# Letting the four columns run innermost in the products of a Winograd-style second convolution

## The chip, the cores and the metric

The kernel runs on all 8 cores of one Trainium2 chip; each core computes two of the 16 images. The metric is the device time of the slowest core in microseconds (us), as the median over runs. A profiled execution has its own time, which stands beside the others.

## The reference

Only what matters here is kept. Layer 0 is a truncated Hartley transform with channel mixing on 20 x 20 modes and a Gaussian blur over all four axes; its output is zero in the image columns 33 to 95. Layer 1 is two 3x3 convolutions with batch norms, PReLUs and a residual:

```
x = _L0_conv_ref(x, L0_conv_w1)                    # 16 x 64 x 128 x 128, float32
out = _bn(x, bn0...); out = _conv3x3(out, w1); out = _bn(out, bn1...); out = _prelu(out, prelu1_a)
out = _conv3x3(out, w2); out = _bn(out, bn2...); out = out + x
return _prelu(out, prelu2_a)
```

## The kernel before

The first 200 us load the input over DMA, transform and mix it. After that layer 1 runs on the nonzero columns alone. Pairs of neighbouring image columns lie across the 128 partitions (2 columns x 64 channels), and an image has 9 groups (`G`) of 4 column pairs `e` each; with two images per core there are 18 groups. The rows `h` (128 of them) lie along the free dimension.

The second convolution works along `h` with the two-outputs-from-four-products scheme: `v_f` holds, for each column pair, four sequences `m` of 64 values (sums and differences of neighbouring rows). ACT rounds it into `v_hi`, and DVE makes the rest `v_lo`; both are float32r tiles `[128, 14, 4, 64]`, so the 64 `h` of one (column, m) are side by side and the next column is 256 elements (1024 bytes) further.

TensorE (PE) computes per group 4 `m` x 2 weight positions `t` x 3 terms (`w_hi*v_hi`, `w_hi*v_lo`, `w_lo*v_hi`), which is 24 matmuls of 256 columns, all from line 1162 in `conv2`. `m` 0 and 3 go to one PSUM bank (`A_BANK`, one of three), `m` 1 and 2 to `B_BANK`. On top of the A bank come the residual's matmuls (line 1187, the helper loop over `turn`): `yt` times `rowfun`, 4 columns of 128 rows. A turn holds three columns, so a group takes them as 3+1, 2+2 or 1+3; two or three go together as three float32r matmuls, and a single one as a float32 matmul, which is two PE instructions.

Behind PE, per group: ACT copies the B bank to `m12` (L626); POOL makes sum and difference `pq` (L392, L393); DVE adds `pq` to the A bank and writes `y2` (L875, `sum2`); DVE makes `y3`, the PReLU (L885, `final_sum`); then four copies scatter `y3` into `obuf`, the image rows of the result, three on ACT (L602) and one on DVE (L891), both from `column_pieces`. In the middle group the pieces are halved. `obuf` is `[128, B, C, N]` with the image columns innermost, so consecutive rows `h` are 128 elements (512 bytes) apart. When all columns of an image are there, POOL fills the constant middle (L461) and SP and ACT store.

In front of PE in the same loop: the transposes of `z` (L1124), the lift of rows (L1148), ACT's `neg1` (L596), DVE's PReLU (L842), POOL's and DVE's `v_f` (L382, L384, L850), `hi` on ACT (L615), `lo` on DVE (L857). During the groups of image 0, PE also runs the first convolution of image 1 (L1112) and its inverse transform (L1078). Everything is ordered by hand: each engine's program is written out group by group, with semaphores between engines and no scheduler. The addition `y` in a profile row stands for `y2` and `y3`, `m` for `m12`.

Before, the order inside every PSUM bank, `m12`, `pq`, `y2` and `y3` is column pair outermost and row innermost (`e`, half `s`, `h`).

Of the kernel before, what the change touches and what calls it, by code (L numbers as in the profile page):

```python
# [6 lines left out]
ALU = mybir.AluOpType  # L7
F32 = mybir.dt.float32
F32R = mybir.dt.float32r
# [3 lines left out]
CORES, IMAGES, C, N, K = 8, 16, 64, 128, 20  # L13
# [5 lines left out]
NP = 2 * (K + 1)  # L19
# [56 lines left out]
G = 9  # L76
# [9 lines left out]
A_BANK, B_BANK, Z1_BANK, TURN_BANK = (0, 1, 2), 3, 4, 5  # L86
# [36 lines left out]
def conv_seq_kernel(nc, x, wmix, wconv, pcol, prow, fwd, f2tab, cblur, ytab, lift, rowfun, ident, out):  # L123
    with ExitStack() as ctx:
# [3 lines left out]
        def sb(name, shape, dt=F32, stack=ctx):  # L128
            return stack.enter_context(nc.sbuf_tensor(name, shape, dt))

        bank = ctx.enter_context(nc.psum_tensor("bank", [128, 8, 512], F32))
# [3 lines left out]
        ident_sb = sb("ident_sb", [128, 128])  # L135
        ytab_sb = sb("ytab_sb", [128, YTAB])
        lift_sb = sb("lift_sb", [3 * NP, N])
        rowfun_sb = sb("rowfun_sb", [3 * NP, 3, N])
        rowfun_hi = sb("rowfun_hi", [3 * NP, 3, N], F32R)
        rowfun_lo = sb("rowfun_lo", [3 * NP, 3, N], F32R)  # L140
        pcol_sb = sb("pcol_sb", [128, 14])
        coef = sb("coef", [128, 20])

# [6 lines left out]
        first = ExitStack()  # L150
# [27 lines left out]
        yt = sb("yt", [3 * NP, NO // 3, 128])  # L178
        yt_hi = sb("yt_hi", [3 * NP, NO // 3, 128], F32R)
        yt_lo = sb("yt_lo", [3 * NP, NO // 3, 128], F32R)  # L180
# [2 lines left out]
        v_f = sb("v_f", [128, AR, 4, 4, N // 2])  # L183
        v_hi = sb("v_hi", [128, VS + 2, 4, N // 2], F32R)
        v_lo = sb("v_lo", [128, VS + 2, 4, N // 2], F32R)
        m12 = sb("m12", [128, 4, 2, N // 2])
        pq = sb("pq", [128, 4, 2, N // 2])
        y2 = sb("y2", [128, 2, 512])
        y3 = sb("y3", [128, 2, 512])
        obuf = sb("obuf", [128, B, C, N])  # L190
# [68 lines left out]
        pq_ready = sem("pq_ready")  # L259
# [10 lines left out]
        SH0, B1, B2, C1, S0, SIGN2 = (coef[:, i:i + 1] for i in (1, 2, 3, 4, 9, 18))  # L270
# [35 lines left out]
        def column_pieces(n, pieces):  # L306

            b, g = n // G, n % G
            e = 4 * g + 1
            for e0, ne in [(e, 4)] if g != 4 else [(e, 1), (e + 2, 2)]:  # L310
                w0 = 2 * e0 + 92 if e0 < EPAD else 2 * (e0 - EPAD - 1)
                q = (e0 - e) * N
                for half, par in pieces:
                    src = y3[par * C:(par + 1) * C, n % 2, q:q + ne * N].rearrange(
                        "p (e h) -> p e h", e=ne)[:, :, half * 64:half * 64 + 64]
                    dst = obuf[half * C:(half + 1) * C, b, :, w0 + par:w0 + par + 2 * ne - 1:2]
                    yield dst.rearrange("p h e -> p e h"), src, SIGN2[par * C:(par + 1) * C]

        def store_rows(engine, b, t, rows):

# [46 lines left out]
        def _(pool):  # L367
# [19 lines left out]
            def sums_and_differences(g):  # L387

                pool.wait_ge(m12_out, g + 1)
                if g > 0:  # L390
                    pool.wait_ge(y2_ready, g)
                pool.tensor_tensor(pq[:, :, 0], m12[:, :, 0], m12[:, :, 1], ALU.add)  # L392
                pool.tensor_tensor(pq[:, :, 1], m12[:, :, 0], m12[:, :, 1], ALU.subtract).then_inc(pq_ready, 1)  # L393

            pool.wait_ge(zeroed, 1)
            pool_steps = [0]
# [78 lines left out]
        def _(act):  # L475
# [32 lines left out]
            for k in range(KH // 2):  # L508

                act.wait_ge(mix_full, k + 1)  # L510
                for p in range(2):
                    rows = slice(p * C, (p + 1) * C)
                    src = flat[rows, 2 * k * MIX_ROW:(2 * k + 2) * MIX_ROW].rearrange("q (i n) -> q i n", i=2)
                    src = src[:, :, 0:KH * MG].rearrange("q i (j m) -> q i j m", m=MG)
# [105 lines left out]
            def step(b, g, more):  # L620
                if g >= 0:
                    act.wait_ge(m12_full, G * b + g + 1)
                    if G * b + g > 0:

                        act.wait_ge(pq_ready, G * b + g)
                    act.activation(m12[:, :, :, :], bank[:, B_BANK, :].rearrange("p (e s h) -> p e s h", e=4, s=2),  # L626
                                   ACT.Copy).then_inc(m12_out, 1)
                if g + LA < more:
                    neg_lift(b, g + LA)
                if g + LA + 1 < more:  # L630
                    zt_evac(b, g + LA + 1)
                if G * b + g > 0 and g >= 0:
                    columns(G * b + g - 1)
                if g > 0 and (g + 2) % 3 == 0 and g + 2 < more:
                    repeat_lo(G * b + g + 2)
                if 0 <= g + HI < more:
                    if g >= 0:

                        act.wait_ge(conv_full, G * b + g + 1)
# [42 lines left out]
        def _(dve):  # L682
# [186 lines left out]
            def sum2(b, g):  # L869

                dve.wait_ge(pq_ready, G * b + g + 1)
                dve.wait_ge(conv_full, G * b + g + 1)
                if G * b + g >= 2:
                    dve.wait_ge(y3_ready, G * b + g - 1)
                dve.tensor_tensor(y2[:, (G * b + g) % 2].rearrange("p (e h s) -> p e s h", e=4, s=2), pq[:, :, :, :],  # L875
                                  bank[:, A_BANK[g % 3], :].rearrange("p (e s h) -> p e s h", e=4, s=2),
                                  ALU.add).then_inc(y2_ready, 1)

            def final_sum(b, g):
# [79 lines left out]
        def _(pe):  # L959
# [190 lines left out]
                last.then_inc(z1_full, 1)  # L1150

            def conv2(b, g, more, part):
                halves = {m: bank[:, bk, :].rearrange("p (e s h) -> p e s h", e=4, s=2)[:, :, s]
                          for m, bk, s in ((0, A_BANK[g % 3], 0), (3, A_BANK[g % 3], 1), (1, B_BANK, 0), (2, B_BANK, 1))}

                def products(ms, t):


                    at = 4 * (g % 3) + t
                    for m in ms:  # L1160
                        for k, (w, v) in enumerate(((w_hi[1], v_hi), (w_hi[1], v_lo), (w_lo[1], v_hi))):
                            last = pe.matmul(halves[m], w[:, 2 * m + t, :], v[:, at:at + 4, m, :],  # L1162
                                             start=t == 0 and k == 0 and m == ms[0],
                                             stop=t == 1 and k == 2 and m == 2)
                    return last

                if part == 1:
                    if G * b + g >= 3:
                        pe.wait_ge(y2_ready, G * b + g - 2)
                    for t in range(2):  # L1170
                        products((0, 3), t)
                    if g % 3 == 0:
                        if b < B - 1 or g == 0:
                            pe.wait_ge(yt_lo_ready, 3 * b + g // 3 + 1)
                        else:
                            pe.wait_ge(yt_lo_by_pool, g // 3)
                    if G * b + g == 0:
                        pe.wait_ge(rowfun_split, 1)

                    first, end = 4 * g, 4 * g + 4  # L1180
                    for turn in range(first // 3, (end + 2) // 3):
                        n0, n1 = max(first, 3 * turn), min(end, 3 * turn + 3)
                        dst = bank[:, A_BANK[g % 3], (n0 - first) * N:(n1 - first) * N]

                        terms = [(yt, rowfun_sb)] if n1 - n0 == 1 else [(yt_hi, rowfun_hi), (yt_lo, rowfun_hi), (yt_hi, rowfun_lo)]
                        for k, (v, fun) in enumerate(terms):
                            last = pe.matmul(dst, v[:, turn, :], fun[:, n0 - 3 * turn:n1 - 3 * turn, :].rearrange("p e h -> p (e h)"),  # L1187
                                             start=False, stop=n1 == end and k == len(terms) - 1)
                    last.then_inc(conv_full, 1)
                    return  # L1190
                pe.wait_ge(v_lo_ready, G * b + g + 1)
                if G * b + g > 0:
                    pe.wait_ge(m12_out, G * b + g)
                products((1, 2), 0)

# [44 lines left out]
def tables():  # L1240
# [17 lines left out]
    k = np.arange(K)  # L1258
# [18 lines left out]
    for q in range(3):  # L1277

        rowfun[q, :, q] = np.concatenate([funs[:, 0::2], funs[:, 1::2]], 1)
    rowfun = rowfun.reshape(3 * NP, 3, N)  # L1280
    keep = ((pos < WLO) | (pos >= WHI)).astype(np.float64)
    scale = 0.5 / (N * N)
    rc, rs = rc * keep[:, None] * scale, rs * keep[:, None] * scale
# [76 lines left out]
```

## Time and profile before

| | |
|---|---|
| median of 3 runs | 341.54 us (341.32 to 342.0) |
| the profiled execution, whole | 339.72 us |
| its span on the slowest core (core 7) | 338.1 us |
| the spans of the eight cores | 335.5 to 338.1 us |
| busy in the span, PE / DVE / ACT / POOL | 293.2 / 240.9 / 213.9 / 112.0 us |

The span is from the first to the last instruction of a core. A busy time counts the modelled duration of each matmul, and neighbouring matmuls overlap, so PE's pace is read from the starts of consecutive matmuls and not from their lengths. Rows of a group give the count of its instructions and the mean duration of one.

### The profile page before, as it was taken

Reading aid. Unit: us, or ns where it says so; the run is one execution under the profiler, and the core shown is the slowest. Engines: PE = TensorE matmul, PEld = TensorE weight load, DVE = VectorE, ACT = ScalarE, POOL = GpSimd, SP = SyncE. Lnnn points to the kernel's source line nnn. Section 1 sums busy time; section 2 is a strip of 40 time slices with the busy share of each in tenths; the row PEclk is TensorE's granted clock in tenths of the full one; section 3 lists DMA queues with packets and bytes.
Section 4 is the critical chain, followed back from the end, with each engine's and each line's share of the span. In section 5 each row is a group of like instructions: output and inputs, shape, how many; then the busy total and the mean of one; then the engine's idle time right before and its main releaser. Section 6 shows DMA issues by size and latency. Waiting matters only on the chain.

```text
span 338.1 us, 6915 instructions; the slowest of 8 cores (335.5 to 338.1 us)
## 1 busy us (share of the span) xinstructions
PE 293.2 (87%) x2322; PEld 280.8 (83%) x2322; DVE 240.9 (71%) x350; ACT 213.9 (63%) x318; POOL 112.0 (33%) x124
## 2 busy tenths in 40 slices
PE   0799998999998999999997999999999999968500
PEld 0799988998998989899987898999999998958500
DVE  0578887887897888656475248998886887979600
ACT  2667766767767767111126469799998998857610
POOL 8000000000000000031883038466465469997500
PEclk9999999999999999999999799999999999997955
DMA  5999999999999999997000000000000026650078
GB/s 140 330 337 334 334 336 342 320 319 344 336 330 346 333 319 320 337 329 258 3 2 2 1 0 2 2 0 4 0 2 0 3 46 159 172 126 0 3 189 307
DMA packets 13546, 59.70 MB, mean 177 GB/s; under 512 B 1740, under 2 KB 2504, under 8 KB 12488
## 3 DMA queue, kind: packets, MB, share of 16 engines
q1 hardware_dynamic: 13192, 57.16, 52.4%
q10 hardware_dynamic: 320, 2.10, 1.8%
q8 instruction: 20, 0.33, 0.4%
q14 instruction: 14, 0.11, 0.1%
HBM read 50.87 MB, written 8.39 MB: 175 GB/s over the span
## 4 chain that ended last, share of the span: by engine, by line
PE 36%; DMA 33%; DVE 7%; POOL 7%; ACT 6%; issue 5%; SPq 0%; POOLq 0%; DVEq 0%; ACTq 0%
DMA ring<-in_x_dram 33%; PE bank L1162 8%; PE bank L1112 7%; PE bank L1030 7%; PE bank L1148 3%; PE bank L1013 3%; DVE x_lo L745 3%; ACT x_hi L492 3%; PE bank L1078 3%; PE bank L1187 2%; POOL v_f L384 2%; ACT obuf L602 1%; PE bank L1124 1%; POOL v_f L382 1%; POOL pq L392 1%
## 5 line engine op out<-in xcount | busy, mean ns | idle before, releaser
L745 DVE TENSOR_TENSOR x_lo<-ring,x_hi 128x1280 fp32r<-128x1280 f32 (+1 forms) x65 | 95.0, 1467 | 17.7 <-ACT x_hi L492 17.0
L492 ACT ACTIVATE x_hi<-ring 128x1280 fp32r<-128x1280 f32 (+1 forms) x65 | 81.7, 1259 | 39.8 <-DMA ring<-in_x_dram 39.3
L993 PE MATMUL bank<-x_hi,fwd_split 128*80 128x256 f32 x640 | 86.2, 285 | 15.4 <-ACT x_hi L492 15.2
L993 PEld LDWEIGHTS bank<-x_hi,fwd_split 128*80 128x80 f32 x640 | 77.5, 151 | 19.6 <-issue 19.5
L298 POOL TENSOR_TENSOR xx<-hbuf 64x40 f32<-64x40 f32 (+1 forms) x8 | 2.7, 337 | 141.2 <-ACT hbuf L502 138.3
L1162 PE MATMUL bank<-v_hi,w_hi 128*128 128x256 f32 x144 | 43.0, 298 | 6.3 <-DVE v_lo L857 3.4
L602 ACT ACTIVATE obuf<-y,coef 64x256 f32<-64x256 f32 (+2 forms) x59 | 41.3, 700 | 8.1 <-DVE y L885 7.6
L999 PE MATMUL bank<-x_lo,fwd_split 128*80 128x256 f32 x320 | 44.5, 285 | 0.0
L1162 PE MATMUL bank<-v_hi,w_lo 128*128 128x256 f32 x144 | 41.0, 285 | 0.0
L1162 PE MATMUL bank<-v_lo,w_hi 128*128 128x256 f32 x144 | 40.8, 284 | 0.0
L999 PEld LDWEIGHTS bank<-x_lo,fwd_split 128*80 128x80 f32 x320 | 37.6, 149 | 0.0
L1162 PEld LDWEIGHTS bank<-v_hi,w_hi 128*128 128x128 f32 x144 | 27.7, 193 | 7.6 <-issue 7.3
L382 POOL TENSOR_TENSOR v_f<-act_f 128x512 f32<-128x512 f32 x18 | 22.3, 1240 | 25.2 <-DVE act_f L842 25.2
L1162 PEld LDWEIGHTS bank<-v_lo,w_hi 128*128 128x128 f32 x144 | 27.9, 193 | 0.3
L392 POOL TENSOR_TENSOR pq<-m 128x256 f32<-128x256 f32 x18 | 19.0, 1055 | 27.1 <-ACT m L626 26.6
L1162 PEld LDWEIGHTS bank<-v_hi,w_lo 128*128 128x128 f32 x144 | 27.7, 192 | 0.0
L857 DVE TENSOR_TENSOR v_lo<-v_f,v_hi 128x1024 fp32r<-128x1024 f32 x18 | 26.0, 1443 | 1.4 <-ACT v_hi L615 1.0
L842 DVE SCALAR_TENSOR_TENSOR act_f<-neg,coef,bank 128x512 f32<-128x512 f32 x18 | 13.4, 743 | 15.4 <-ACT neg L596 15.3
L1030 PE MATMUL bank<-xx,ring 128*128 128x112 f32 x200 | 22.5, 275 | 0.0
L1030 PEld LDWEIGHTS bank<-xx,ring 128*128 128x128 f32 x200 | 22.4, 192 | 0.0
L735 DVE COPY tbuf<-bank 128x160 f32<-128x160 f32 x32 | 14.4, 449 | 10.0 <-PE bank L973 10.0
L615 ACT ACTIVATE v_hi<-v_f 128x1024 fp32r<-128x1024 f32 x18 | 19.0, 1057 | 2.2 <-PE bank L1187 1.6
(128 smaller groups left out, 505.6 us busy)
## 6 DMA issues: line engine op xcount, KB each, us to landing
ring<-in_x_dram SPq DMA_DIRECT2D x63, 640.0 KB, 16.8
ring<-in_wmix_dram SPq DMA_DIRECT2D x10, 640.0 KB, 19.0
out_dram<-obuf SPq DMA_DIRECT2D x12, 512.0 KB, 5.7
out_dram<-obuf ACTq DMA_DIRECT2D x4, 512.0 KB, 10.9
w_f<-in_wconv_dram SPq DMA_DIRECT2D x1, 768.0 KB
f_sb<-in_f2tab_dram SPq DMA_DIRECT2D x1, 487.0 KB, 17.3
ring<-in_x_dram SPq DMA_DIRECT2D x1, 384.0 KB, 15.9
prow_sb<-in_prow_dram SPq DMA_DIRECT2D x1, 320.0 KB, 16.5
```

What stands on the lines that cost most here:

```text
L382: pool.tensor_tensor(v[:, :, 0:4:3, :], a[:, :, 0:N].rearrange("p e (h s) -> p e s h", s=2), a[:, :, 2:2 + N].rearrange("p e (h s) -> p e ...
L392: pool.tensor_tensor(pq[:, :, 0], m12[:, :, 0], m12[:, :, 1], ALU.add)
L492: act.activation(x_hi[:, n % 2, part], ring[:, n % XR, part], ACT.Copy).then_inc(x_hi_ready, 1)
L602: last = act.activation(dst, src, ACT.Copy, scale=sign)
L615: last = act.activation(v_hi[:, at:at + 4], v_f[:, (G * b + j) % AR], ACT.Copy)
L745: dve.tensor_tensor(x_lo[:, n % 2, part], ring[:, n % XR, part], x_hi[:, n % 2, part].bitcast(F32), ALU.subtract).then_inc(x_lo_ready, 1)
L857: last = dve.tensor_tensor(v_lo[:, at:at + 4], v_f[:, n % AR], v_hi[:, at:at + 4].bitcast(F32), ALU.subtract)
L993: pe.matmul(full, fwd_split[:, t, i * NF:i * NF + BF], x_hi[:, n % 2, i * XW:(i + 1) * XW], start=i + t == 0, stop=False)
L999: last = pe.matmul(full, fwd_split[:, 0, i * NF:i * NF + BF], x_lo[:, n % 2, i * XW:(i + 1) * XW], start=False, stop=i == BI - 1)
L1030: last = pe.matmul(flat[:, at:at + MIX_WIDE], ring[:, n % XR, m * 128:(m + 1) * 128], xx[cut][:, x_at:x_at + MIX_WIDE], start=True, stop=True)
L1112: last = pe.matmul(bank[:, z_bank(b, n), 0:12 * NP], w[:, 2 * kh + t, :], v[:, 12 * k + t:12 * k + t + 12, :], start=m == 0, stop=m == len ...
L1162: last = pe.matmul(halves[m], w[:, 2 * m + t, :], v[:, at:at + 4, m, :], start=t == 0 and k == 0 and m == ms[0], stop=t == 1 and k == 2 an ...
```

## The change

Inside the banks and behind them, the four columns become the innermost dimension: a bank holds `(s, h, e)` in place of `(e, s, h)`. `v_hi` and `v_lo` stay as they are, so the products now read their 256 columns with `e` innermost: four elements that are 1024 bytes apart, then one element on in `h` and again. Their output in PSUM is 256 elements in a row. `rowfun` is stored with its three columns innermost, and its matmuls read two of three (float32r) or one of three (float32) and write two or one of four neighbouring elements; three columns together are now one pair and one single.

```diff
-        rowfun_sb = sb("rowfun_sb", [3 * NP, 3, N])
+        rowfun_sb = sb("rowfun_sb", [3 * NP, N, 3])
...
-        m12 = sb("m12", [128, 4, 2, N // 2])
-        pq = sb("pq", [128, 4, 2, N // 2])
+        m12 = sb("m12", [128, 2, 2 * N])
+        pq = sb("pq", [128, 2, 2 * N])
...
-                    src = y3[par * C:(par + 1) * C, n % 2, q:q + ne * N].rearrange(
-                        "p (e h) -> p e h", e=ne)[:, :, half * 64:half * 64 + 64]
+                    src = y3[par * C:(par + 1) * C, n % 2].rearrange(
+                        "p (h e) -> p h e", e=4)[:, half * 64:half * 64 + 64, e0 - e:e0 - e + ne]
                     dst = obuf[half * C:(half + 1) * C, b, :, w0 + par:w0 + par + 2 * ne - 1:2]
-                    yield dst.rearrange("p h e -> p e h"), src, SIGN2[par * C:(par + 1) * C]
+                    yield dst, src, SIGN2[par * C:(par + 1) * C]
...
-                dve.tensor_tensor(y2[:, (G * b + g) % 2].rearrange("p (e h s) -> p e s h", e=4, s=2), pq[:, :, :, :],
-                                  bank[:, A_BANK[g % 3], :].rearrange("p (e s h) -> p e s h", e=4, s=2),
+                dve.tensor_tensor(y2[:, (G * b + g) % 2].rearrange("p (h s e) -> p s h e", s=2, e=4),
+                                  pq[:, :, :].rearrange("p s (h e) -> p s h e", e=4),
+                                  bank[:, A_BANK[g % 3], :].rearrange("p (s h e) -> p s h e", s=2, e=4),
...
-                            last = pe.matmul(halves[m], w[:, 2 * m + t, :], v[:, at:at + 4, m, :],
+                            last = pe.matmul(halves[m], w[:, 2 * m + t, :], v[:, at:at + 4, m, :].rearrange("p e h -> p h e"),
...
-                        terms = [(yt, rowfun_sb)] if n1 - n0 == 1 else [(yt_hi, rowfun_hi), (yt_lo, rowfun_hi), (yt_hi, rowfun_lo)]
-                        for k, (v, fun) in enumerate(terms):
-                            last = pe.matmul(dst, v[:, turn, :], fun[:, n0 - 3 * turn:n1 - 3 * turn, :].rearrange("p e h -> p (e h)"),
-                                             start=False, stop=n1 == end and k == len(terms) - 1)
+                        for n in range(n0, n1):
+                            if (n - first) % 2 == 0 and n + 2 <= n1:
+                                for v, fun in ((yt_hi, rowfun_hi), (yt_lo, rowfun_hi), (yt_hi, rowfun_lo)):
+                                    last = pe.matmul(rows[:, :, n - first:n - first + 2], v[:, turn, :],
+                                                     fun[:, :, n - 3 * turn:n - 3 * turn + 2],
+                                                     start=False, stop=n + 2 == end and fun is rowfun_lo)
+                            elif (n - first) % 2 == 0 or n == n0:
+                                last = pe.matmul(rows[:, :, n - first:n - first + 1], yt[:, turn, :],
+                                                 rowfun_sb[:, :, n - 3 * turn:n - 3 * turn + 1],
+                                                 start=False, stop=n + 1 == end)
```

No instruction changes its place; what changes is the shape of what stands there. On PE, at the end of group 0 of image 0, the last products and the residual's matmuls stood like this (the shape is that of the output, `128x4x64` being four separate runs of 64):

```order
L1162 MATMUL bank<-v_hi,w_hi 128x4x64
L1162 MATMUL bank<-v_lo,w_hi 128x4x64
L1162 MATMUL bank<-v_hi,w_lo 128x4x64
L1187 MATMUL bank<-rowfun_hi,yt_hi 128x384
L1187 MATMUL bank<-rowfun_hi,yt_lo 128x384
L1187 MATMUL bank<-rowfun_lo,yt_hi 128x384
L1187 MATMUL bank<-rowfun_sb,yt 128x128
```

And now at the same place:

```order
L1162 MATMUL bank<-v_hi,w_hi 128x256
L1162 MATMUL bank<-v_lo,w_hi 128x256
L1162 MATMUL bank<-v_hi,w_lo 128x256
L1189 MATMUL bank<-rowfun_hi,yt_hi 128x128x2
L1189 MATMUL bank<-rowfun_hi,yt_lo 128x128x2
L1189 MATMUL bank<-rowfun_lo,yt_hi 128x128x2
L1193 MATMUL bank<-rowfun_sb,yt 128x128 x2
```

The products' outputs became one run, the three residual matmuls of 384 columns became 256 columns in 128 pairs, and one more single column was added.

On ACT, in step 1 of image 0, the scatter into `obuf` stood among its neighbours like this:

```order
L626 ACTIVATE m<-bank 128x512
L596 ACTIVATE neg<-bank 128x512
L587 ACTIVATE zt<-bank 126x512
L602 ACTIVATE obuf<-y,coef 64x4x64 x3
L609 ACTIVATE v_lo<-v_lo 128x256
L615 ACTIVATE v_hi<-v_f 128x1024
```

Now:

```order
L625 ACTIVATE m<-bank 128x512
L595 ACTIVATE neg<-bank 128x512
L586 ACTIVATE zt<-bank 126x512
L601 ACTIVATE obuf<-y,coef 64x64x4 x3
L608 ACTIVATE v_lo<-v_lo 128x256
L614 ACTIVATE v_hi<-v_f 128x1024
```

The three pieces hold the same 256 elements per partition, written as 64 rows of four in place of four columns of 64; DVE's piece (L891) changes in the same way.

## Rows read from the trace of the kernel before

**Rows 1.** The page: busy time, share of the span and instructions of the five engines.

```profile
PE 293.2 (87%) x2322; PEld 280.8 (83%) x2322; DVE 240.9 (71%) x350; ACT 213.9 (63%) x318; POOL 112.0 (33%) x124
```

**Rows 2.** Stages: window, its length, busy (count) of PE, PEld, DVE, ACT, POOL; clock, DMA.

```profile
213.50:268.76 55.26, 55.11 (x423) 52.82 (x422) 47.03 (x65) 51.06 (x91) 31.10 (x34) 1.00 0.01 1
268.76:317.74 48.98, 42.95 (x331) 41.51 (x329) 42.72 (x49) 39.01 (x62) 39.66 (x38) 0.97 0.36 87
...
305.80:308.90 3.10, 3.10 (x16) 3.10 (x16) 2.81 (x5) 2.74 (x5) 2.21 (x3) 0.50 0.00 0
```

**Rows 3.** The chain that ended last, in image 0: start, length, engine, line, count.

```profile
236.54 1.42 PE bank L1162 x12
237.95 0.89 PE bank L1148 x8
```

**Rows 4.** The same chain in image 1.

```profile
272.80 0.65 ACT obuf L602
...
305.14 1.31 DVE obuf L891 x2
...
310.97 1.03 DVE obuf L891
...
321.69 0.72 ACT obuf L602
```

**Rows 5.** PE and what it waited for, 205 to 323 us: total, times, longest.

```profile
PE bank L1162 <- DVE v_lo L857: 3.4, 4, 2.1
...
PE bank L1162 <- ACT v_lo L609: 2.9, 2, 2.2
```

**Rows 6.** One of the three product groups by line and shape: busy, mean ns.

```profile
L1162 PE MATMUL bank<-v_hi,w_lo 128*128 128x256 f32 x144 | 41.0, 285 | 0.0
```

**Rows 7.** Groups by line and shape: accesses that jump, on ACT and DVE.

```profile
L602 ACT ACTIVATE obuf<-y,coef 64x256 f32<-64x256 f32 x47 | 35.6, 758 | 5.9 <-DVE y L885 5.5
...
L602 ACT ACTIVATE obuf<-y,coef 64x128 f32<-64x128 f32 x6 | 3.3, 544 | 0.1
...
L819 DVE TENSOR_SCALAR yr<-bank,coef 128x476 f32<-128x476 f32 x2 | 2.2, 1102 | 0.0
...
L821 DVE TENSOR_SCALAR yr<-bank,coef 128x408 f32<-128x408 f32 x1 | 1.0, 982 | 2.7 <-ACT u L540 2.7
...
L782 DVE TENSOR_TENSOR mixed<-bank,diff 64x40 f32<-64x40 f32 x18 | 3.9, 218 | 0.2
...
L782 DVE TENSOR_TENSOR mixed<-bank,diff 64x20 f32<-64x20 f32 x4 | 0.7, 182 | 0.1
```

**Rows 8.** Groups by line and shape: accesses in one run, or two elements apart.

```profile
L615 ACT ACTIVATE v_hi<-v_f 128x1024 fp32r<-128x1024 f32 x17 | 18.0, 1057 | 2.2 <-PE bank L1187 1.6 <-POOL v_f L384 0.3
...
L617 ACT ACTIVATE v_hi<-v_f 128x256 fp32r<-128x256 f32 x5 | 2.0, 402 | 0.0
...
L831 DVE TENSOR_TENSOR u_lo<-u,u_hi 128x504 fp32r<-128x504 f32 x2 | 1.4, 678 | 0.9 <-ACT u_hi L563 0.9
...
L875 DVE TENSOR_TENSOR y<-pq,bank 128x512 f32<-128x512 f32 x18 | 12.4, 688 | 8.0 <-POOL pq L393 4.8 <-PE bank L1187 2.6 <-issue 0.3
```

**Rows 9.** PE in order of time, image 1: start, length; 15 products lie between.

```profile
305.73 0.42 PE L1162 MATMUL bank<-v_hi,w_hi 128*128 128x256 f32 x1
...
308.94 0.38 PE L1187 MATMUL bank<-rowfun_hi,yt_hi 126*128 126x384 f32 x1
```

**Rows 10.** The residual's matmuls in order of time, image 1.

```profile
290.34 0.34 PE L1187 MATMUL bank<-rowfun_hi,yt_hi 126*128 126x384 f32 x1
290.52 0.33 PE L1187 MATMUL bank<-rowfun_hi,yt_lo 126*128 126x384 f32 x1
...
295.56 0.28 PE L1187 MATMUL bank<-rowfun_hi,yt_hi 126*128 126x256 f32 x1
295.68 0.28 PE L1187 MATMUL bank<-rowfun_hi,yt_lo 126*128 126x256 f32 x1
```

**Rows 11.** DVE's last `sum2` in order of time, with its wait.

```profile
319.18 0.69 DVE L875 TENSOR_TENSOR y<-pq,bank 128x512 f32<-128x512 f32 x1 [1.41 <-POOL pq L393]
```

More of the change, by code:

```diff
@@ L137, in conv_seq_kernel @@
         lift_sb = sb("lift_sb", [3 * NP, N])
-        rowfun_sb = sb("rowfun_sb", [3 * NP, 3, N])
-        rowfun_hi = sb("rowfun_hi", [3 * NP, 3, N], F32R)
-        rowfun_lo = sb("rowfun_lo", [3 * NP, 3, N], F32R)
+        rowfun_sb = sb("rowfun_sb", [3 * NP, N, 3])
+        rowfun_hi = sb("rowfun_hi", [3 * NP, N, 3], F32R)
+        rowfun_lo = sb("rowfun_lo", [3 * NP, N, 3], F32R)
         pcol_sb = sb("pcol_sb", [128, 14])
@@ L311, in column_pieces @@
                 w0 = 2 * e0 + 92 if e0 < EPAD else 2 * (e0 - EPAD - 1)
-                q = (e0 - e) * N
                 for half, par in pieces:
-                    src = y3[par * C:(par + 1) * C, n % 2, q:q + ne * N].rearrange(
-                        "p (e h) -> p e h", e=ne)[:, :, half * 64:half * 64 + 64]
+                    src = y3[par * C:(par + 1) * C, n % 2].rearrange(
+                        "p (h e) -> p h e", e=4)[:, half * 64:half * 64 + 64, e0 - e:e0 - e + ne]
                     dst = obuf[half * C:(half + 1) * C, b, :, w0 + par:w0 + par + 2 * ne - 1:2]
-                    yield dst.rearrange("p h e -> p e h"), src, SIGN2[par * C:(par + 1) * C]
+                    yield dst, src, SIGN2[par * C:(par + 1) * C]
         def store_rows(engine, b, t, rows):
@@ L391, in sums_and_differences @@
                     pool.wait_ge(y2_ready, g)
-                pool.tensor_tensor(pq[:, :, 0], m12[:, :, 0], m12[:, :, 1], ALU.add)
-                pool.tensor_tensor(pq[:, :, 1], m12[:, :, 0], m12[:, :, 1], ALU.subtract).then_inc(pq_ready, 1)
+                pool.tensor_tensor(pq[:, 0], m12[:, 0], m12[:, 1], ALU.add)
+                pool.tensor_tensor(pq[:, 1], m12[:, 0], m12[:, 1], ALU.subtract).then_inc(pq_ready, 1)
             pool.wait_ge(zeroed, 1)
@@ L625, in step @@
                         act.wait_ge(pq_ready, G * b + g)
-                    act.activation(m12[:, :, :, :], bank[:, B_BANK, :].rearrange("p (e s h) -> p e s h", e=4, s=2),
+                    act.activation(m12[:, :, :], bank[:, B_BANK, :].rearrange("p (s n) -> p s n", s=2),
                                    ACT.Copy).then_inc(m12_out, 1)
@@ L1152, in conv2 @@
             def conv2(b, g, more, part):
-                halves = {m: bank[:, bk, :].rearrange("p (e s h) -> p e s h", e=4, s=2)[:, :, s]
+                halves = {m: bank[:, bk, :].rearrange("p (s h e) -> p s h e", s=2, e=4)[:, s]
                           for m, bk, s in ((0, A_BANK[g % 3], 0), (3, A_BANK[g % 3], 1), (1, B_BANK, 0), (2, B_BANK, 1))}
@@ L1182, in conv2 @@
                         n0, n1 = max(first, 3 * turn), min(end, 3 * turn + 3)
-                        dst = bank[:, A_BANK[g % 3], (n0 - first) * N:(n1 - first) * N]
-                        terms = [(yt, rowfun_sb)] if n1 - n0 == 1 else [(yt_hi, rowfun_hi), (yt_lo, rowfun_hi), (yt_hi, rowfun_lo)]
-                        for k, (v, fun) in enumerate(terms):
-                            last = pe.matmul(dst, v[:, turn, :], fun[:, n0 - 3 * turn:n1 - 3 * turn, :].rearrange("p e h -> p (e h)"),
-                                             start=False, stop=n1 == end and k == len(terms) - 1)
+                        rows = bank[:, A_BANK[g % 3], :].rearrange("p (h e) -> p h e", e=4)
+                        for n in range(n0, n1):
[8 more added lines that the diff above has]
+                                                 start=False, stop=n + 1 == end)
                     last.then_inc(conv_full, 1)
@@ L1279, in tables @@
         rowfun[q, :, q] = np.concatenate([funs[:, 0::2], funs[:, 1::2]], 1)
-    rowfun = rowfun.reshape(3 * NP, 3, N)
+    rowfun = rowfun.reshape(3 * NP, 3, N).transpose(0, 2, 1)
     keep = ((pos < WLO) | (pos >= WHI)).astype(np.float64)
```

## The prediction

> **What bounds the kernel now.** The page's busy times show PE first (293.2 of 338.1 us) [rows 1], but they mix stages, so the stage of the groups is read next. From 213.50 to 268.76 us, the groups 1 to 8 of image 0, PE is busy 55.11 of 55.26 us at a granted clock of 1.00; from 268.76 to 317.74, the groups of image 1, it is 42.95 of 48.98 [rows 2]. The chain that ended last says the same: in image 0 it consists of PE's pieces alone, 12 products in 1.42 us, eight float32 lift instructions in 0.89 and so on without a gap [rows 3], while in image 1 it runs over ACT's and DVE's `obuf` writes too [rows 4]. PE waits for `v_lo` six times, 3.4 + 2.9 = 6.3 us in all, nearly all of it there [rows 5]. So two things decide: the pace of the products, of which any lengthening counts in full in image 0 and, past some 6 us, in image 1; and the copies behind PE, which count in image 1 alone.
>
> The pace of a product is 1.42 / 12 = 0.118 us, and 0.117 is used [rows 3]; the 285 ns of the grouped row are modelled lengths that overlap [rows 6]. 256 columns at one per cycle of 2.4 GHz are 0.107 us. There are 3 x 144 = 432 products [rows 6].
>
> **The change, part by part.** *The scatter into `obuf`.* A piece writes elements 512 bytes apart and takes 758 ns for 256 [rows 7]. The same number in one run takes ACT 402 ns [rows 8]. After the change a piece writes four elements 8 bytes apart and then jumps. `sum2` already writes at that pitch, and its 512 elements take 688 ns, against 678 ns for 504 in one run [rows 8]: such a pitch is free. So I take 402 ns, a gain of 0.35 us a piece; bounds nothing and 0.35. Where PE bounds, this is hidden except behind the very last product.
>
> *`m12`, `pq`, `sum2`, `y3`.* The same elements, in runs or at a pitch of 8 bytes; nothing, by the two rows just compared.
>
> *The products' reads.* This is the part that decides. Today PE reads 64 neighbours and jumps; afterwards every column is 1024 bytes from the one before. No row shows PE reading so. The nearest rows are of other engines, by the slope between two sizes, so that the fixed part drops out:
> - ACT writing `obuf`, 512 bytes apart: (758 - 544) / 128 = 1.67 ns an element, against (1057 - 402) / 768 = 0.85 in one run [rows 7, 8].
> - DVE writing `yr`, 168 bytes apart: (1102 - 982) / 68 = 1.76 ns [rows 7].
> - DVE reading `diff` 16 bytes apart (and PSUM 64 apart): (218 - 182) / 20 = 1.80 ns [rows 7].
>
> Two engines, reads and writes, 16 to 512 bytes apart: always 1.67 to 1.80 ns. In shares of what a run costs these differ; in time they agree, which reads like a cost of the memory and not of the engine. PE in a run wants a column each 0.46 ns (0.117 / 256), so it would feel the same price most. Lower bound: nothing, 0.117. Between: one column per 0.833 ns, 0.213, the pace that PE has at the granted clock of 0.50 [rows 2], where 15 products take 308.94 - 305.73 = 3.21 us [rows 9], with nothing added to 256 x 0.833. I take 1.70 ns, since three rows agree on it: 256 x 1.70 = 0.435 us, longer by 0.318. Over 432 products: **+137.4 us**. With 1.67 to 1.80 ns it is 134 to 149.
>
> The rule that speaks to this is in the Trainium skill (Advanced Engine Details and Errata, SBUF Cachelines): lines are 16 bytes, at least two accesses must fall into a line to hide the memory's latency, and a new line with each access is penalised. The rows of ACT and DVE above agree with it; whether PE obeys it no row of before shows. With the rule the sum is the one here; without it, it is that of the first rival.
>
> *What absorbs it.* PE's 6.3 us of waits in image 1 go, since the `v_lo` chain then has more time per group. The stretch at half clock goes too, as a product then takes longer than 0.213 anyway: 15 x 0.097 = 1.4 us. Together **-7.7 us**.
>
> *The residual's matmuls.* In the 12 groups that split 3+1 or 1+3, three of 384 columns (0.18 us each) become three of 256 (0.12) plus one float32 single of two instructions (0.111 each, as the lift's 0.89 / 8): -0.53 + 0.35 + 0.22, 12 times, +0.6 us [rows 3, 10]. They now read two or one of three neighbours, a pitch of 12 bytes, between 8 (free) and 16 (full price). At full price 72 float32r matmuls would cost 0.318 more and 48 instructions of singles 0.107 more, 28 us; I take about a fifth, 5. **+5.6 us**, bounds 0.6 and 28.6.
>
> The singles also write PSUM 16 bytes apart, and the Trainium skill (the same page, PSUM Cachelines) says that patterns that are not contiguous slow matmuls and that two neighbours at a time are best. A price of 1.70 ns there is the 0.107 us already within the bound; the pairs keep that rule.
>
> *The tail.* DVE's last `sum2` waits 1.41 us, for `pq` [rows 11]. When the last 12 products take 5.2 us, `pq` is long done, and about 1.2 of it goes; the last two `obuf` pieces on ACT gain 0.7. **-1.9 us**.
>
> **Sum** against the profiled execution's 339.72: 339.7 + 137.4 - 7.7 + 5.6 - 1.9 = 473.1 us. The median of the runs is 1.8 above that execution, so I forecast **475 us**, with an own range of 466 (1.67 ns, residual 0.6) to 492 (1.80 ns, residual 11).
>
> **Rivals.**
> - *PE reads jumping columns at full pace* (faster). Image 0 stays as it is, +0.6/2 for the singles; in image 1 the pieces on the chain shorten: about seven on ACT by 0.35 (one of three neighbours is shown at 272.80, the last at 321.69) and three on DVE (305.14, 310.97) by about as much [rows 4], 3.4 us in all. 339.7 - 2.9 + 1.8 = 338.5, between 333 and 341. For it: no row shows PE slowed by an address pattern, and its 64-element runs cost nothing now. Against: every jumping row on another engine is slowed. It decides as long as 216 products of image 0 lose less than the 2.8 us won, which is a pace below 0.130 us.
> - *PE fetches one column per 0.833 ns* (half its pace). 432 x 0.096 = 41.5; 339.7 + 41.5 - 7.7 + 0.6 - 1.9 + 1.8 = 374 us. For it: a jump costs ACT 1.67 / 0.85, a factor of two, and as a factor the same would hold for PE. Against: DVE, at another speed, shows the same nanoseconds.
> - *Half way*, a price between 0.9 and 1.6 ns: 380 to 465 us.
>
> **How the numbers follow.** 1.67 to 1.80 ns: 0.43. Half pace: 0.28. Between: 0.09. Above 492: 0.01. No penalty: 0.19, of which 0.15 is faster, 0.03 the same (within 0.2%, about what a measurement of this kernel can tell) and 0.01 slower. The predicted time is that of the first. The range goes from just under the half-pace case to the top of the first, 371 to 492, and leaves out the 0.19 and 0.01. Faster 0.15, same 0.03, slower 0.82.
>
> **What the changed profile would show.** The starts of consecutive products 0.43 us apart (half pace: 0.21; first rival: 0.117) at a granted clock of 1.00. The chain made of PE from 207 us to the last product, in image 1 too, with no wait for `v_lo`. `obuf` pieces of about 0.40 us on ACT. The residual's pairs at 0.12 to 0.2 us. The last `sum2` without a wait for POOL. The forecast is wrong if PE's reads follow another law than ACT's and DVE's, which is its weakest step; it is too low if the granted clock falls to half because the columns come slowly, as every matmul beside the products would then take twice as long.

## The result and the profile after

The changed kernel is slower, by far less than forecast: 349.62 us median (348.71 to 350.74, 4 runs) against 341.77 for the kernel before beside it; ratio 1.023, 95% interval [1.0197, 1.0263]. The forecast was 475 us in a range of 371 to 492. The sign was right, the size was wrong by a factor of 17 (+134 us forecast, +7.9 measured), and the range missed.

The profiled execution took 348.71 us, its span 347.2 us on core 6. Its stages are cut at the first product of image 0, the first of image 1 and the end of PE's work; the first two rows are of the kernel after. Columns are as in [rows 2].

```profile
205.36:275.58 70.22, 70.10 (x492) 67.92 (x491) 52.93 (x73) 54.09 (x103) 35.10 (x39) 1.00 0.00 1
275.58:327.20 51.62, 49.99 (x343) 49.26 (x341) 39.75 (x47) 35.79 (x64) 37.02 (x38) 0.97 0.34 83
```

The same cuts of the kernel before:

```profile
206.30:268.76 62.46, 62.06 (x480) 59.60 (x479) 53.90 (x72) 56.60 (x102) 36.38 (x39) 1.00 0.01 1
268.76:317.74 48.98, 42.95 (x331) 41.51 (x329) 42.72 (x49) 39.01 (x62) 39.66 (x38) 0.97 0.36 87
```

Image 0 grew by 7.8 us, image 1 by 2.6; the stretch ahead is 0.9 shorter in this execution and the one behind 0.4, which makes the 9.1 us between the two spans. The rows are of two different cores, 6 and 7: core by core, image 0 grew by 7.7 to 7.8 us on all eight, and the stretch behind PE's work is 1.6 to 2.0 shorter. In image 0 PE is busy throughout in both; in image 1 its busy time rose from 43.0 to 50.0, so that it now fills nearly all of that stage.

The chain shows which of PE's pieces grew. This is one group of image 0 in the kernel after (start, length, engine, line, count), to be read beside [rows 3]:

```profile
238.87 1.69 PE bank L1162 x12
240.56 0.89 PE bank L1148 x8
241.45 0.44 PE bank L1124 x4
241.89 1.68 PE bank L1162 x12
243.57 1.03 PE bank L1189 x6
```

Twelve products take 1.68 us, 0.140 each, in place of 1.42. Six residual pairs take 1.03 us, 0.172 each, though they have the 256 columns that took 0.12 in one run [rows 10]. In the groups with a split turn the residual reads (same view, another group):

```profile
236.29 0.52 PE bank L1189 x3
236.81 0.68 PE bank L1193 x4
```

That is 1.20 us where three matmuls of 384 columns and one single took 0.75. The lift's eight instructions take 0.89 us as before.

What PE waits for between 205 and 330 us is now one row, where [rows 5] had six waits and 6.3 us (total, times, longest):

```profile
PE bank L1162 <- DVE v_lo L856: 1.6, 1, 1.6
```

And the copies, by line and shape, in place of 758 and 544 ns [rows 7]:

```profile
L601 ACT ACTIVATE obuf<-y,coef 64x256 f32<-64x256 f32 x47 | 27.4, 584 | 3.7 <-DVE y L885 3.2
...
L601 ACT ACTIVATE obuf<-y,coef 64x128 f32<-64x128 f32 x6 | 2.5, 412 | 0.1
```

The price of the jumping copy fell by half of what was expected: 584 ns, not 402.

### The profile page after: what moved, and what is told of

It is laid out like the page before. It is cut to its first block, busy times and chain, and to the rows that moved or that the text cites. A ratio compares the mean times of both kernels' runs of the same rounds, so it can differ in the third digit from the quotient of the medians.

```text
span 347.2 us, 6963 instructions; the slowest of 8 cores (343.5 to 347.2 us)
## 1 busy us (share of the span) xinstructions
PE 306.7 (88%) x2346; PEld 295.2 (85%) x2346; DVE 236.8 (68%) x350; ACT 206.2 (59%) x318; POOL 106.9 (31%) x124
## 4 chain that ended last, share of the span: by engine, by line
PE 54%; DMA 27%; DVE 7%; issue 3%; ACT 3%; SPq 0%; DVEq 0%; ACTq 0%
DMA ring<-in_x_dram 27%; PE bank L1162 15%; PE bank L1112 7%; PE bank L1030 6%; PE bank L993 5%; PE bank L1148 4%; PE bank L1189 3%; PE bank L1078 3%; PE bank L1013 3%; DVE x_lo L744 3%; PE bank L1124 2%; ACT x_hi L491 2%; PE bank L1193 2%; PE bank L999 2%; DVE mixed L781 1%
## 5 line engine op out<-in xcount | busy, mean ns | idle before, releaser
L1162 PE MATMUL bank<-v_hi,w_hi 128*128 128x256 f32 x144 | 46.0, 320 | 1.7 <-DVE v_lo L856 1.6
L1162 PE MATMUL bank<-v_hi,w_lo 128*128 128x256 f32 x144 | 44.5, 309 | 0.0
L1162 PE MATMUL bank<-v_lo,w_hi 128*128 128x256 f32 x144 | 44.4, 308 | 0.0
L601 ACT ACTIVATE obuf<-y,coef 64x256 f32<-64x256 f32 (+2 forms) x59 | 32.4, 549 | 4.8 <-DVE y L885 4.2
L381 POOL TENSOR_TENSOR v_f<-act_f 128x512 f32<-128x512 f32 x18 | 20.8, 1157 | 25.4 <-DVE act_f L841 25.4
L856 DVE TENSOR_TENSOR v_lo<-v_f,v_hi 128x1024 fp32r<-128x1024 f32 x18 | 26.7, 1485 | 0.6 <-ACT v_hi L614 0.6
L874 DVE TENSOR_TENSOR y<-pq,bank 128x512 f32<-128x512 f32 x18 | 12.4, 687 | 15.1 <-PE bank L1189 9.4
```

The costliest lines, as they stand in the source:

```text
L381: pool.tensor_tensor(v[:, :, 0:4:3, :], a[:, :, 0:N].rearrange("p e (h s) -> p e s h", s=2), a[:, :, 2:2 + N].rearrange("p e (h s) -> p e ...
L601: last = act.activation(dst, src, ACT.Copy, scale=sign)
L856: last = dve.tensor_tensor(v_lo[:, at:at + 4], v_f[:, n % AR], v_hi[:, at:at + 4].bitcast(F32), ALU.subtract)
```

## The experiments

All ratios are against the kernel before, run on the same chip in turns. "Pace" is the distance between starts of neighbouring products, from a chain row's length over its 12. Two readings of the loss are tested first: that it is PE's reads of the products (A), and that it is the residual's matmuls or what stands around (B).

**e1: the products' part alone.** On the kernel before:

```diff
-                halves = {m: bank[:, bk, :].rearrange("p (e s h) -> p e s h", e=4, s=2)[:, :, s]
+                halves = {m: bank[:, bk, :].rearrange("p (s h e) -> p s h e", s=2, e=4)[:, s]
...
-                            last = pe.matmul(halves[m], w[:, 2 * m + t, :], v[:, at:at + 4, m, :],
+                            last = pe.matmul(halves[m], w[:, 2 * m + t, :], v[:, at:at + 4, m, :].rearrange("p e h -> p h e"),
```

> The kernel before, with only the products reading their columns with the four column pairs innermost and writing 256 elements in a row; everything behind still takes the bank in the old order, so the values it works on are permuted and only the time is of use. Theory A (PE's pace is the loss, a product 0.140 us in place of 0.117 because of its read): products start 0.140 us apart, image 0 longer by 216 x 0.023 = 5.0 us, image 1 by 5.0 less what its 6 us of waits absorb, 0 to 2; total 346 to 349. Theory B (the loss comes from the residual's matmuls alone and the products' pace follows from what is around them): pace 0.117, total 341 to 342.

344.73 us, ratio 1.0104 [1.0075, 1.0133]: +3.6 us by the ratio, under A's 346 to 349. The pace is A's; one group's products and residual in the chain:

```profile
235.56 1.68 PE bank L1162 x12
237.24 0.74 PE bank L1187 x5
```

Image 0, first product to first product of image 1, takes 274.08 - 207.51 = 66.6 us, 4.1 over before's 62.5. Image 1, from its first product to the last start on PE, takes 49.1 us, 48.6 before, so its waits absorb nearly all: A, with a loss in image 0 a little under the 5.0 expected.

**e2: the residual's part alone.** The three `rowfun` tiles, their table and the loop over `n` of the change, on the kernel before.

> The kernel before, with only the residual's matmuls in the new form (pairs and singles, three columns of rowfun innermost, written two or one of four); the products keep the old order, so the sum in the bank mixes two orders and only the time is of use. Theory A: float32r pairs 0.172 us and float32 single instructions 0.17 us apart whatever the products do; image 0 longer by 3.7 us, image 1 by 0 to 1; total 345 to 347. Theory B (residual costs all): total 349 to 351.

344.27 us, ratio 1.0096 [1.006, 1.0132]: +3.3 us. The residual's rows are those of the changed kernel while the products keep 0.118:

```profile
234.69 1.42 PE bank L1162 x12
236.11 0.52 PE bank L1189 x3
236.63 0.68 PE bank L1193 x4
...
242.80 1.04 PE bank L1189 x6
```

So the residual, a side matter in the forecast, costs nearly as much as the products; neither A nor B holds alone, and the two together make most of the 7.9.

**e3: everything but the jumping read.** On the changed kernel:

```diff
-                halves = {m: bank[:, bk, :].rearrange("p (s h e) -> p s h e", s=2, e=4)[:, s]
+                halves = {m: bank[:, bk, :].rearrange("p (s e h) -> p s e h", s=2, e=4)[:, s]
...
-                            last = pe.matmul(halves[m], w[:, 2 * m + t, :], v[:, at:at + 4, m, :].rearrange("p e h -> p h e"),
+                            last = pe.matmul(halves[m], w[:, 2 * m + t, :], v[:, at:at + 4, m, :],
```

> The changed kernel with the products reading runs of 64 as before, still writing 256 elements in a row; the order in the bank is then not the one that is taken out, so only the time is of use. Theory A: pace 0.117, image 0 at 3.7 us over before (residual), image 1 at or below before since the scatter is shorter: 342 to 345. If the products' read is not what slows them, it stays at 348 to 350.

344.42 us, ratio 1.0089 [1.006, 1.0119], as A has it: products back at 0.118, and 4.8 us under the changed kernel by the ratios. The output is one run in both, so it is the read that costs and not the write. The part that stands out is what it does not gain: it holds the shorter copies and yet is no better than e2, which lacks them.

**e4: the same writes without touching PE.** On the kernel before, the copies alone walk the columns innermost:

```diff
-                    yield dst.rearrange("p h e -> p e h"), src, SIGN2[par * C:(par + 1) * C]
+                    yield dst, src.rearrange("p e h -> p h e"), SIGN2[par * C:(par + 1) * C]
```

> The kernel before, complete, with one edit: the copies into obuf walk the four column pairs innermost, so they read y3 with a jump of 512 bytes at each element and write four elements 8 bytes apart, as the changed kernel writes them. PE's program is untouched. Theory A (a jump among four lines that come round again costs a reader little, as PE's 0.09 ns a column says): pieces of 0.5 to 0.58 us as in the changed kernel, image 1 shorter by 2 to 3 us, total 338 to 340. Theory C (the price of the prediction, 1.7 ns for every jump, holds for ACT and DVE reads): pieces of 0.62 us or more, gain at most 1 us, 340.5 to 342.

342.11 us, ratio 1.0016 [0.9997, 1.0035], no gain. The copies are no shorter (758 before):

```profile
L602 ACT ACTIVATE obuf<-y,coef 64x256 f32<-64x256 f32 x47 | 35.7, 760 | 5.0 <-DVE y L885 4.7
```

A copy that reads four places in turn takes ACT as long as one that writes with jumps. It still writes four neighbours a row, which with a read in one run took 584 ns, so the price of the read alone is not separated. So theory C holds for ACT, while PE takes the same order at 0.14 us in place of 0.43. PE and ACT differ, and the next runs ask how.

**f1, f2, f3: which jumps cost PE.** On e1, only the order of the read changes, the output stays one run. The reads in turn (the outputs are reshaped to match):

```diff
-                            last = pe.matmul(halves[m], w[:, 2 * m + t, :], v[:, at:at + 4, m, :].rearrange("p e h -> p h e"),
+f1                          v[:, at:at + 4, m, :].rearrange("p e (a b) -> p e b a", b=2)
+f2                          v[:, at:at + 4, m, :].rearrange("p e (a b) -> p e b a", b=4)
+f3                          v[:, at:at + 4, :, 16 * m:16 * m + 16].rearrange("p e q h -> p h (e q)")
```

> The kernel before; the products read their 256 columns 8 bytes apart (every second of a run of 64, then the others) and write 256 elements in a row. Only the pace of the products is looked at; the values behind are permuted. Theory P (PE pays a fixed small price whenever the next column is not in the same 16 bytes): two neighbours at this pitch share 16 bytes, so every second column pays, 0.117 to 0.13 us. Theory R (PE keeps a few recent places at hand, and a price arises only for a place not met lately): 0.117.

> As the run with 8 bytes, but 16 bytes apart (every fourth of a run of 64; 16 such places in turn, then the next of each). Theory P: as in the changed kernel, 0.140 us. Theory R: with 16 places in turn in place of four, a recent one is no longer at hand, and a product takes much longer, towards 0.43 us.

> As the run with 8 bytes, but 256 bytes apart: 16 rows (four columns by four sequences) in turn, then one element on; the products then read other data than they should. Theory P: 0.140 us, as the distance does not matter. Theory R: towards 0.43 us.

One run each: 379.48, 382.85 and 399.39 us. Rows of the chain, of f1:

```profile
230.25 2.72 PE bank L1162 x12
```

of f2:

```profile
230.72 2.78 PE bank L1162 x12
```

and of f3:

```profile
231.75 3.22 PE bank L1162 x12
```

Paces of 0.227, 0.232 and 0.268 us. Theory P is wrong: the price is not one per jump, as a pitch of 8 bytes, with two elements in the same 16 bytes, costs far more than the 1024 bytes of the change. R is right that 16 places in turn are dear, but wrong on f1, and none of them reaches 0.43.

**f4: read or write in the residual.** On the changed kernel, the pairs and singles read one run and write as they did:

```diff
-                                                     fun[:, :, n - 3 * turn:n - 3 * turn + 2],
+                                                     fun[:, :, :].rearrange("p h e -> p (h e)")[:, 0:2 * N].rearrange("p (h e) -> p h e", e=2),
...
-                                                 rowfun_sb[:, :, n - 3 * turn:n - 3 * turn + 1],
+                                                 rowfun_sb[:, :, :].rearrange("p h e -> p (h e)")[:, 0:N].rearrange("p (h e) -> p h e", e=1),
```

> The changed kernel; the residual's matmuls read one run of rowfun (wrong values) and still write two or one of four neighbours. If the read at a pitch of 12 bytes is what slows them, pairs return from 0.172 to 0.117 us and singles from 0.17 to 0.111; if the write into PSUM with gaps does, they stay at 0.17.

346.75 us in one run. Four instructions of singles and three pairs:

```profile
228.75 0.45 PE bank L1193 x4
229.20 0.35 PE bank L1189 x3
```

0.112 and 0.117 us: the read at 12 bytes was the whole price, and the writes into PSUM with gaps, two of four or one of four elements, cost nothing. The Trainium skill (Advanced Engine Details and Errata, PSUM Cachelines) says that patterns that are not contiguous slow matmuls much; for these writes the measurement says otherwise, for the pairs as for the singles.

**f5, f6, f7: how many places in turn.** On e1 again:

```diff
-                            last = pe.matmul(halves[m], w[:, 2 * m + t, :], v[:, at:at + 4, m, :].rearrange("p e h -> p h e"),
+f5                          v[:, at:at + 4, m, :].rearrange("p e (a b) -> p b a e", b=4)
+f6                          v[:, at:at + 4, m // 2 * 2:m // 2 * 2 + 2, 32 * (m % 2):32 * (m % 2) + 32].rearrange("p e q h -> p h e q")
+f7                          v[:, at:at + 4, m, :].rearrange("p (f e) h -> p f h e", e=2)
```

> The kernel before; the products read the four columns in turn, 1024 bytes apart as in the changed kernel, but go on 16 bytes in place of 4, so that no 16 bytes are met again until 64 columns later. Values behind are permuted; only the pace is looked at. Theory R (cheap because the next turn finds the places of the last turn again): as dear as the run 16 apart, 0.23 us or more. Theory G (a short inner dimension of four is cheap whatever its addresses): 0.140 us.

> As f5, but eight rows in turn (four columns by two neighbouring sequences) with one element on after each turn, 32 turns; other data than it should be. Theory R with room for at least eight places: 0.140 us; with room for four: 0.23 us or more, as with 16 rows in turn (0.270).

> As f5, but two columns in turn (1024 bytes apart) over all 64 rows, then the other two; values behind are permuted. Theory R: at or under the changed kernel's 0.140 us, 0.117 to 0.140. If the price is one per jump, 0.140 as well, since every column still jumps.

383.5, 387.96 and 340.22 us in one run each. Chain rows of f5:

```profile
231.19 2.92 PE bank L1162 x12
```

of f6:

```profile
233.47 2.95 PE bank L1162 x12
```

and of f7:

```profile
231.34 1.34 PE bank L1162 x12
```

f5 decides between R and G. It takes the same four columns in turn as the change and differs only in going on by 16 bytes, not 4, and its pace is 0.243 us against 0.140. So the change's read is cheap because the next turn takes the neighbours of what the last one took. With eight places in turn that is lost (0.246); with two it is fully there, and a product takes 0.112 us, less than the 0.114 to 0.118 of runs of 64 (twelve take 1.37 to 1.42 us). The eight and the sixteen also hold places 256 bytes apart, where the change's four are 1024 apart; no run separates the number of places from their distance.

| order of the read | pace, us | ns a column |
|---|---|---|
| runs of 64 (before) | 0.118 | 0.46 |
| two in turn, next neighbour (f7) | 0.112 | 0.44 |
| four in turn, next neighbour (the change) | 0.140 | 0.55 |
| eight in turn, next neighbour (f6) | 0.246 | 0.96 |
| sixteen in turn, next neighbour (f3) | 0.268 | 1.05 |
| four in turn, 16 bytes on (f5) | 0.243 | 0.95 |
| 8 bytes on (f1) | 0.227 | 0.89 |
| 16 bytes on (f2) | 0.232 | 0.91 |

One reading fits most of these: PE would fetch 8 bytes in some 0.9 ns, and two float32 neighbours would share a fetch if the second is asked for before more than a few other places were. A run or two in turn then pays half a fetch a column (0.45), a pitch of 8 or 16 bytes a whole one (0.9), and the pairs of `rowfun` at 12 bytes, of which every other pair straddles two such places, three quarters (0.68; measured 0.172 / 256 = 0.67). It gives neither the 0.55 of four in turn, between a half and a whole, nor the 1.05 of sixteen. It is an inference from the paces; no run looks at a fetch itself.

**g1: the copies alone, PE as before.** The change's two lines of `column_pieces` on the kernel before.

> The kernel before, PE's program untouched; only the copies into obuf read and write as in the changed kernel (one run of y3, four elements 8 bytes apart written), so the values land permuted. Theory S (the first rival's sum of the prediction): pieces of ACT near 0.58 us, DVE's near 0.5, image 1 shorter by 3.4 us, total 338 to 339. Theory T (in image 1 the groups wait for DVE's and POOL's work on v, and ACT's copies stand beside that): image 1 shorter by at most 1 us, 340.5 to 342.

341.17 us, ratio 0.997 [0.9941, 0.9999]. Image 1, measured as in e1, takes 50.0 us on the core shown (48.6 before), but that core has two stretches at half clock there, where every core of the kernel before has one. Cores 1 and 2 have one as well, and there it takes 48.5. The copies are short:

```profile
L601 ACT ACTIVATE obuf<-y,coef 64x256 f32<-64x256 f32 x47 | 27.6, 587 | 5.4 <-DVE y L884 5.0
```

Theory T holds: 47 pieces of ACT by 0.17 and 17 of DVE by 0.2 us are 11 us of two engines' work, of which image 1 gains 0.1 and the total 0.4 to 1.0. What is gained lies behind PE. In the kernel before, the last `m12` on ACT follows the copies of the group before without a gap; here it waits for PE instead, and from PE's last start to the first store it is 3.7 us, in place of 5.1 on the same core 6. The first rival's 3.4 us were never there to be had.

**h1: the residual's read mended in the complete kernel.** The changed kernel with `rowfun` in three rows of 128 as before:

```diff
-                                                     fun[:, :, n - 3 * turn:n - 3 * turn + 2],
+                                                     fun[:, n - 3 * turn:n - 3 * turn + 2, :].rearrange("p e h -> p h e"),
```

> The changed kernel, complete, with rowfun kept as before (three separate rows of 128) and its pairs read as two rows in turn, singles as one run; the writes with gaps stay. If the residual's loss is its read at a pitch of 12 bytes: pairs at 0.112 to 0.117 us, singles at 0.111, total 3 us under the changed kernel, 346 to 347.5. If two in turn is cheap only for the products, pairs stay at 0.17 and the total at 349 to 350.

345.85 us, ratio 1.0124 [1.0099, 1.0149], 3.6 under the changed kernel by the ratios. Pairs and singles are at 0.113 and 0.112 us:

```profile
231.85 0.45 PE bank L1193 x4
232.29 0.34 PE bank L1189 x3
```

**h2, h3: pairs of columns.** The products read two columns in turn, and everything behind holds two columns innermost; the copies write pair by pair (h2) or row by row (h3). The core of h2 against the changed kernel, with `rowfun` as in h1:

```diff
-                halves = {m: bank[:, bk, :].rearrange("p (s h e) -> p s h e", s=2, e=4)[:, s]
+                halves = {m: bank[:, bk, :].rearrange("p (s f h e) -> p s f h e", s=2, f=2, e=2)[:, s]
...
-                            last = pe.matmul(halves[m], w[:, 2 * m + t, :], v[:, at:at + 4, m, :].rearrange("p e h -> p h e"),
+                            last = pe.matmul(halves[m], w[:, 2 * m + t, :], v[:, at:at + 4, m, :].rearrange("p (f e) h -> p f h e", e=2),
```

> A complete version with the columns side by side in pairs: the products read two columns in turn (f7), the residual's pairs too, and m12, pq, y2, y3 hold two columns innermost; the copies write two elements 8 bytes apart, then the next row. If the whole loss of the change is PE's reads, nothing of it is left: products at 0.112 us, image 0 at 62 us or below, copies of 0.5 to 0.62 us on ACT, total 338.5 to 341. If anything else of the layout costs (the additions, the writes into PSUM, the order), it is above 342.

> As h2, but the copies go row by row and write all four columns of a row before the next, reading y3 in two places in turn. If the copies' price is set by the places written, this is shorter than h2's (four elements per place in place of two), near the 0.58 us of the changed kernel; if by the reads too, it is longer. Total within 1 us of h2.

h2: 340.01 us, ratio 0.9959 [0.9941, 0.9977]; h3: 340.16 us, ratio 0.9958 [0.9935, 0.9982]. Both are 0.4% faster than the kernel before and 2.7% faster than the changed one, by the ratios. In h2, image 0 (the cuts as above) is 1.2 us shorter than before:

```profile
207.07:268.32 61.25, 60.76 (x491) 58.44 (x490) 54.30 (x72) 54.87 (x103) 37.18 (x39) 1.00 0.01 1
268.32:318.30 49.98, 41.91 (x343) 40.63 (x341) 42.71 (x49) 36.39 (x64) 38.83 (x39) 0.97 0.37 86
```

Image 1 is 1.0 us longer on this core, which has its half clock late, from 310.3 us on, as the changed kernel has; on core 2, which has it early alone, it takes 48.0 us to PE's last start, 48.6 before. ACT's copies take 639 ns in h2 and 589 in h3, so writing more neighbours per row helps a little, and it moves the total by nothing that can be told. Nothing of the change's loss is left once PE reads two columns in turn.

## Why the prediction was wrong, step by step

- **What bounds the kernel: right.** In image 0 a lengthening of PE counted nearly in full (e1: 4.1 of 4.9 us, e2: 3.0 of 3.7, the change: 7.8 of 8.6), and image 1 absorbed part of it in its waits.
- **The price of the products' read: wrong, and this is the step that failed.** PE "would feel the same price most", 1.70 ns a column, +137.4 us. Measured: 0.55 ns a column, 0.140 us a product, 432 x 0.023 = 9.9 us of PE's time. Two errors lie in it. The law of ACT and DVE was carried to PE: jumps that really are jumps cost PE 0.9 to 1.05 ns a column (f2, f3, f5), a little over half of 1.70 and nearer to the half-pace rival (0.833 ns, 374 us, against 382.85 for f2). And the change's order was taken for such a jump, when each of its four places goes on to its next neighbour in the next turn; f5 shows that this return is what makes it cheap. The rivals allowed only for no price or for one per column, so the real case lay between two of them. That the kernel became slower fits the forecast's own threshold, as 0.140 us is above the 0.130 at which the first rival turns; but the residual alone would have made it slower too (e3: 344.42 us with products at 0.118).
- **The Trainium skill's rule (Advanced Engine Details and Errata, SBUF Cachelines)** was held against the change. The direction agrees. Two accesses into the same 16 bytes did not suffice for PE: f1 has them, at 0.227 us, and f2 has one in a row, at 0.232. The rule speaks of successive accesses; the change's return after three others is not such a case, and cost a fifth more, 0.140 us.
- **What absorbs it: right for the waits, wrong for the clock, 7.7 forecast.** Of the 6.3 us of waits 1.6 remain. The 1.4 us for the half clock were not there to be won: in e2 two cores have such a stretch at the place where the kernel before has it, six have none, and image 1 takes 49.3 us on all eight. In the changed kernel it came later, on the last products of image 1, on seven cores. Core 3 waited the same 1.6 us for `v_lo` just before, kept the granted clock of 1.00, and its image 1 is 1.0 us shorter than that of core 6 above. Image 1 on core 3, and the stretch on core 6 at half clock (0.50, the 1.2 GHz level):

```profile
274.27:324.85 50.58, 48.94 (x343) 48.16 (x341) 40.27 (x47) 35.91 (x64) 36.99 (x38) 1.00 0.36 85
...
318.40:321.80 3.40, 3.40 (x18) 3.40 (x17) 1.46 (x3) 2.15 (x4) 1.81 (x3) 0.50 0.02 5
```

In f4 and h1 it is the same: 50.9 to 51.0 us to PE's last start where the half clock falls on the last products, 49.7 to 49.8 where it falls earlier or not at all. The forecast's last condition, a clock that falls because columns come slowly, did not arise: in f1, f2, f3, f5 and f6 it stayed at 1.00 through both images on every core.
- **The residual: right that it costs, 5.6 forecast, the bound 28.6.** Twelve groups by 0.45 and six by 0.33 us are 7.4 us of PE's time, and 3.3 us of total alone (e2). f4 shows it was the read and not the write, as taken. That a fifth of the full price came out near for the pairs (0.055 us, about 0.06 forecast) is luck: 12 bytes were placed between 8, taken as free, and 16, and for PE 8 cost as much as 16 (f1, f2). For an instruction of the singles it was over half, 0.058 of 0.107 us.
- **The copies: half right.** 402 ns were forecast, by a row in one run, and 584 came: four elements 8 bytes apart are not free for ACT when the next four are a row away. As forecast they are hidden where PE bounds. Their worth in image 1 was overrated by the first rival: 3.4 us, against 0.1 (g1).
- **The tail: right in mechanism, 1.9 forecast, 1.7 measured.** The last `sum2` waits for PE and no longer for POOL:

```profile
327.42 0.69 DVE L874 TENSOR_TENSOR y<-pq,bank 128x512 f32<-128x512 f32 x1 [2.05 <-PE bank L1189]
```

From PE's last start to the first store it is 3.4 us in place of 5.1 on the same core 6, here before:

```profile
314.65 0.34 PE L1187 MATMUL bank<-rowfun_lo,yt_hi 126*128 126x384 f32 x1
...
319.73 5.62 SPq L322 DMA_DIRECT2D out_dram<-obuf  x4
```

and after:

```profile
326.90 0.35 PE L1189 MATMUL bank<-rowfun_lo,yt_hi 126*128 126x256 f32 x1
...
330.31 5.64 SPq L321 DMA_DIRECT2D out_dram<-obuf  x4
```

The shorter copies alone bring most of it (g1: 3.7). From the first store to the end of the span nothing changed: 16.9 us on core 6 and 15.6 on core 7, before and after.
- **Small sums.** The residual's twelve groups come to +0.5 us by the terms given, not +0.6, and the first rival's to 338.6, not 338.5; nothing hangs on either.

What remains open: e1's and e2's losses add up to 6.9 us, and g1 gains 0.4 to 1.0, while the change loses 7.9, some 1.4 to 2.0 more than its parts. About 1.0 of it is the half clock on the last products of image 1, which e1 has on no core and e2 only where it costs nothing; why core 3 was spared after the same wait is not shown. In image 0, e1 and e2 make 7.1 of the change's 7.8 us, and these 0.7 are not assigned.

## What to carry to other kernels

A price per access belongs to the engine on which it was measured: before carrying it to another, ask for one run that reads in the new order and looks at nothing but the pace. When an order of reading changes, write down the addresses of some ten accesses in a row and ask which of them return to a neighbour of a recent one; two sequences read in turn cost PE nothing here, four a fifth, and eight, some of them 256 bytes apart, doubled it. And shortening an engine's copies is worth only what the chain holds of them: 11 us of copies gave at most one.

## What the runs showed of the hardware that was not expected

- PE read float32r columns from two places in turn slightly faster than in runs of 64: 0.112 against 0.114 to 0.118 us for 256 columns.
- A pitch of 8 bytes costs PE as much as one of 16 (0.227, 0.232 us), while `sum2` on DVE writes at 8 bytes for nothing [rows 8].
- Writes of matmuls into PSUM with gaps, one or two of every four float32 elements, cost nothing measurable (0.112 and 0.117 us an instruction, f4).
- An ACT copy that reads four places in turn takes as long as one that writes with jumps (760 and 758 ns for 256 elements), where PE pays a fifth more for the same order.
- A stretch at half clock cost 1.0 to 1.2 us where it fell on PE's last products of image 1 (the changed kernel, f4, h1), and nothing where it fell some twenty products earlier (f4, h1, e2).
- The stores behind took 16.9 us on core 6 and 15.6 on core 7, in both kernels: what stands behind PE is compared on the same core.
